# Attention and a mixture of experts in one kernel: an order of its own for the last five tiles, expert 0's low parts on GpSimd, and two early blocks from ten tiles in place of three from 13

## What was changed

- The step pipeline ends two steps after the last tile begins; what is left of tiles 11 to 15 is written out on each engine as `drain()`, in an order of its own. Tiles 14 and 15 have an `h` of their own (`h_late`), and the ranks of tiles 11 to 15 go to another PSUM bank.
- `SOON, SOON_TILES` go from 3, 13 to 2, 10: GpSimd loads the lists of two blocks and gathers their rows within `drain()`. Rows of `z2_rows` that tiles 10 to 15 will write are filled with zeros at the start.
- Expert 0's high parts are made on ScalarE in steps 5 to 7 and its low parts on GpSimd in steps 5 to 7 and 14 to 16.
- SyncE stores the rows of tiles 10 to 15 first and then their sums. GpSimd gathers the sums of the first two blocks (`soon_sums`) before the last three tiles' scatters, and waits for all sums first.

```diff
-SOON, SOON_TILES = 3, 13
+SOON, SOON_TILES = 2, 10
+FIRST_DUE = 2
+PADS = 16 * (1 + BATCH)
-FIRST_HIGH = {16: (0,), 17: (1,), 18: (2, 3), 19: (4, 5)}
-FIRST_LOW = {18: (0, 1), 19: (2, 3), 20: (4, 5)}
+FIRST_HIGH = {5: (0, 1), 6: (2, 3), 7: (4, 5)}
+FIRST_LOW = {5: (0,), 6: (1,), 7: (2,), 14: (3,), 15: (4,), 16: (5,)}
+STEPS_BEHIND = 2
...
+        def ranks_of(tile):
+            n = number(tile)
+            return bank[6][:, 0:EXPERTS] if isinstance(n, int) and n >= TILES + STEPS_BEHIND - LIST else ranks_ps
...
+            pipeline(sp, store, SOON_TILES, 0, 0)
+            sp.wait_ge(pad_out, PADS)
+            for n in range(SOON_TILES, TILES):
+                store_rows(tile(n))
+            for n in range(SOON_TILES, TILES):
+                store_sums(tile(n), acc_out)
...
+            def first_low(step):
+                for part in FIRST_LOW.get(step, ()):
+                    pool.wait_ge(hi_done, part + 1)
+                    nc.gpsimd.tensor_tensor(low(0, part), low(0, part).bitcast(F32), high(0, part).bitcast(F32),
+                                            ALU.subtract).then_inc(w_ready, 1)
...
+            def drain():                                  # GpSimd
+                t10, t11, t12, t13, t14, t15 = (tile(n) for n in range(TILES - 6, TILES))
+                sum_of(t12)
+                chosen_so_far(t11)
+                soon_lists()
+                scatter(t10)
+                chosen_so_far(t12)
+                soon_places()
+                gather_rows(0, 0)
+                root(1, t14, xf_done, TILES - 3)
+                root(3, t13, z2_done, TILES - 4)
+                root(1, t15, xf_done, TILES - 2)
+                gather_rows(1, 1)
+                sum_of(t13)
+                scatter(t11)
+                root(3, t14, z2_done, TILES - 3)
+                chosen_so_far(t13)
+                root(3, t15, z2_done, TILES - 2)
+                sum_of(t14)
+                sum_of(t15)
+                chosen_so_far(t14)
+                scatter(t12)
+                chosen_so_far(t15)
+                soon_sums()
+                for t in (t13, t14, t15):
+                    scatter(t)
...
+            def soon_sums():
+                pool.wait_ge(so_far_zero, 1)
+                pool.wait_ge(acc_soon, 16 * SOON_TILES)
+                pool.wait_ge(acc_out, 16 * (TILES - SOON_TILES))
+                for n in range(2):
+                    nc.gpsimd.tensor_copy(add_at[:, n, :], blk[:, n, 0:1]).then_inc(add_at_done, 1)
+                for n in range(2):
+                    wait_apart(pool, add_at_done, n + 1, pool_met)
+                    gather_sums(n)
...
+            def drain():                                  # VectorE, from the last tiles' second half on
...
+                mixed(t15)
+                mixed_stats(t15)
+                norm_moments(3, t15)
+                second_rows(t14)
+                listing(t13)
+                second_rows(t15)
+                choices(t14)
+                choices(t15)
+                listing(t14)
+                listing(t15)
...
+            def drain():                                  # TensorE
+                t11, t12, t13, t14, t15 = (tile(n) for n in range(TILES - 5, TILES))
+                pe.wait_ge(p_done, 2 * TILES)
+                weights_T(t15, 0).then_inc(pT_ps, 1)
+                z2_T(t12)
+                weights_T(t15, 1).then_inc(pT_ps, 1)
+                weights_T(t15, 2).then_inc(pT_ps, 1)
+                ranks(t11)
+                z_T(t13)
+                o_T(t14)
+                logits(t12)
+                all_weighted_values(t15)
+                ranks(t12)
+                projection(t14)
+                mixing(t13)
+                o_T(t15)
+                projection(t15)
+                z_T(t14)
+                mixing(t14)
+                z2_T(t13)
+                z_T(t15)
+                logits(t13)
+                mixing(t15)
+                ranks(t13)
+                z2_T(t14)
+                logits(t14)
+                z2_T(t15)
+                ranks(t14)
+                logits(t15)
+                ranks(t15)
```

More of the change, by code:

```diff
@@ L123, with tile @@
 LN1, XT, QK, PV, PROJ, LN2, MIX, LIST, SCATTER = range(9)
+def tile(n):
+    return Step(n // 2, n % 2, 2)
 def number_is(tile, n):
@@ L296, in xattn_moe @@
         x_sb = tile_sb("x_sb", [P, TILES, D])
+        xf, z, h, h_late = (tile_sb(n, [P, 2, D]) for n in ("xf", "z", "h", "h_late"))
         k_pair = tile_sb("k_pair", [P, BATCH, KD, PAIR, KEYS])
@@ L381, in of, with h_of @@
             return tensor[:, number(tile)]
+        def h_of(tile):
+            n = number(tile)
+            return h_late[:, n - TILES + 2, :] if isinstance(n, int) and n >= TILES - 2 else h[:, tile[1], :]
+        def ranks_of(tile):
+            n = number(tile)
+            return bank[6][:, 0:EXPERTS] if isinstance(n, int) and n >= TILES + STEPS_BEHIND - LIST else ranks_ps
         def late(tile):
@@ L490, in _, with store_rows, store_sums, store @@
             sp.dma_start(z2_rows[TOKENS:TOKENS + P, :], zeros[:, :]).then_inc(pad_out, 16)
+            for b in range(BATCH):
+                sp.dma_start(z2_rows[b * SEQ + SOON_TILES // BATCH * P:(b + 1) * SEQ, :].rearrange("(n p) d -> p n d", p=P),
+                             zeros[:, :].unsqueeze(1).to_broadcast([P, (TILES - SOON_TILES) // BATCH, D])).then_inc(pad_out, 16)
             sp.wait_ge(v_in, 32)
             sp.dma_start(low_cols(0, 0, WCOLS), experts[0]).then_inc(w_in, 16)
-            def store(t):
+            def store_rows(t):
                 sp.wait_ge(z2_done, number(t) + 1)
                 sp.dma_start(z2_tiles[t[0], t[1]], z2[:, t[1], :]).then_inc(z2_out[t[1]], 16)
+            def store_sums(t, landed):
                 sp.wait_ge(acc_done, number(t) + 1)
-                early = not isinstance(number(t), int) or number(t) < SOON_TILES
-                sp.dma_start(out_tiles[t[0], t[1]], of(x_sb, t)).then_inc(acc_soon if early else acc_out, 16)
-            pipeline(sp, store, SOON_TILES, TILES - SOON_TILES, 0)
+                sp.dma_start(out_tiles[t[0], t[1]], of(x_sb, t)).then_inc(landed, 16)
+            def store(t):
+                store_rows(t)
+                store_sums(t, acc_soon)
+            pipeline(sp, store, SOON_TILES, 0, 0)
[4 more added lines that the diff above has]
+                store_sums(tile(n), acc_out)
             sp.wait_ge(w_in, 16)
@@ L594, in root, with sum_of, chosen_so_far, scatter @@
                 nc.gpsimd.tensor_tensor(rstd[norm][:, par, 0:width], var_eps[norm][:, par, 0:width], half_neg[:, 0:width], ALU.pow).then_inc(rs[norm], 1)
+            def sum_of(t):
+                pool.wait_ge(h_done, number(t) + 1)
+                nc.gpsimd.tensor_tensor(of(x_sb, t), of(x1_sb, t), h_of(t), ALU.add).then_inc(acc_done, 1)
+            def chosen_so_far(t):
+                par = t[1]
+                pool.wait_ge(chosen_done, number(t) + 1)
+                wait_count(pool, rank_ps, number(t))
+                if isinstance(number(t), int):
+                    wait_count(pool, before_done, number(t))
+                nc.gpsimd.tensor_tensor(before[:, 1 - par, :], before[:, par, :], chosen[:, par, :], ALU.add).then_inc(before_done, 1)
+                if not late(t):
+                    wait_count(pool, listed[par], 16 * TOPK * t[0])
+                    pool.sem_inc(pool_met, 1)
+                nc.gpsimd.tensor_copy(pair_of(t)[:, :, 0], of(tokens, t)).then_inc(tok_done, 1)
+            def scatter(t):
+                wait_apart(pool, pair_done, number(t) + 1, pool_met)
+                for k in range(TOPK):
+                    nc.gpsimd.indirect_dma_start(
+                        lists, bass.IndirectOffsetOnAxis(ap=pos_of(t)[:, k:k + 1], axis=0),
+                        pair_of(t)[:, k, :], None, bounds_check=LIST_ROWS - 1).then_inc(listed[t[1]], 16)
+            def first_low(step):
[3 more added lines that the diff above has]
+                                            ALU.subtract).then_inc(w_ready, 1)
             def tiles(it):
@@ L598, in tiles @@
                 if within(t6, TILES):
[L600 to L601 removed]
+                    sum_of(t6)
                 if number_is(t0, 0):
@@ L607, in tiles @@
                 if within(t7, TILES):
[L608 to L617, removed]
-                if within(t8, TILES):
[L620 to L624, removed]
+                    chosen_so_far(t7)
+                if within(t8, TILES):
+                    scatter(t8)
+                if isinstance(number(it), int):
+                    first_low(number(it))
                 if within(t4, TILES):
@@ L674, in gather_sums @@
                     bounds_check=TOKENS - 1, oob_is_err=False).then_inc(read[par], 16)
[L676 to L684, removed]
+            def soon_sums():
[7 more added lines that the diff above has]
+                    gather_sums(n)
+            pipeline(pool, tiles, TILES, STEPS_BEHIND, SCATTER, spare=2)
+            drain()
```

(192 more changed lines are left out.)

196 lines of the change are left out of this document (70 added, 126 removed).

## The program it belongs to

```python
x = x + xattn(layernorm(x), ctx, ctx, mask)      # x: (2, 1024, 256), ctx: (2, 77, 256), 16 heads
y = layernorm(x)                                 # then the block below on y, with x added at the end
h = y + layer_norm(y, ln1) @ attn_w.T
t = layer_norm(h, ln2)                           # 2048 tokens of 256
top_vals, top_idx = top_k(t @ gate_w.T, 2)       # 2 of 8 experts
rw = softmax(top_vals)
out = sum over the two chosen e of rw_e * (silu(t @ gate_proj[e].T) * (t @ up_proj[e].T)) @ down_proj[e].T   # 1024 inner
x = x + h + out
```

## The kernel as it stood

| | |
|---|---|
| median of 3 runs | 567.76 us (567.63 to 569.0) |
| profiled execution, its own time | 565.05 us |
| its span | 563.4 us |
| TensorE busy over the span | 516.9 us, 92% |
| VectorE, ScalarE, GpSimd busy | 347.8, 261.2, 248.8 us |
| TensorE busy, 112 to 124 us (tiles in steady state) | 11.92 of 12 us, granted clock 1.00 |
| TensorE busy, 188 to 196 us (last tiles) | 4.26 of 8 us, granted clock 0.50 |
| TensorE busy, 196 to 204 us (last tiles) | 2.50 of 8 us, granted clock 0.50 |
| TensorE busy, 212 to 220 us (experts) | 8.00 of 8 us, granted clock 1.00 |

### One profiled run, no edit

The page is one execution under the profiler, slowest core; times in us unless marked ns, Lnnn a source line. Parts: engine busy times, 40 slices in busy tenths (PEclk is TensorE's granted clock), DMA queues, the critical chain, the costliest instruction groups (busy, mean ns, idle before and its releaser), DMA issues.

```text
span 563.4 us, 13755 instructions
## 1 busy us (share of the span) xinstructions
PE 516.9 (92%) x3389; PEld 445.6 (79%) x3390; DVE 347.8 (62%) x810; ACT 261.2 (46%) x524; POOL 248.8 (44%) x428
## 2 busy tenths in 40 slices
PE   5788999999988459999999999999999999999993
PEld 4566878888867248788888888898888888888882
DVE  3778888888877746343488366456434375477541
ACT  1545657575654332333476254345232363466420
POOL 4022456555456774464444435443543434422222
PEclk9799999999887659999999999999999999999998
DMA  7720010101000066611111565351162111440000
GB/s 255 241 92 20 20 39 20 38 19 37 19 29 30 24 164 189 206 58 48 40 37 37 172 198 192 100 206 37 38 207 87 42 37 37 153 149 30 20 16 27
DMA packets 21511, 48.06 MB, mean 85 GB/s; under 512 B 8336, under 2 KB 13202, under 8 KB 21347
## 3 DMA queue, kind: packets, MB, share of 16 engines
q1 hardware_dynamic: 12440, 34.00, 18.3%
q0 software_dynamic: 7360, 13.19, 7.8%
q10 hardware_dynamic: 1675, 0.46, 0.5%
HBM read 39.30 MB, written 9.39 MB: 86 GB/s over the span
## 4 chain that ended last, share of the span: by engine, by line
PE 74%; DVE 11%; issue 6%; ACT 3%; POOL 3%; DMA 2%; ACTq 1%; POOLq 0%; DVEq 0%; SPq 0%
PE psum L1379 18%; PE psum L1381 17%; PE psum L1380 17%; PE psum L1436 5%; PE psum L1249 4%; PE psum L1265 3%; DVE s_max L895 2%; DVE s_sb L901 2%; PE psum L1289 2%; PE psum L1244 2%; PE psum L1398 1%; PE psum L1330 1%; ACT tT L791 1%; POOL rstd L594 1%; DMA wk<-in_wkT 1%
## 5 line engine op out<-in xcount | busy, mean ns | idle before, releaser
L1379 PE MATMUL psum<-split_w,tb_hi 128*128 x288 | 117.9, 409 | 1.3 <-issue 0.8
L1381 PE MATMUL psum<-split_w,tb_lo 128*128 x288 | 113.7, 395 | 0.0
L1380 PE MATMUL psum<-split_w,tb_hi 128*128 x288 | 113.3, 394 | 0.0
L1189 DVE TENSOR_TENSOR aT_lo<-psum,aT_hi 128x512 fp32r<-128x512 f32 x72 | 46.3, 685 | 78.2 <-ACT aT_hi L845 78.2
L1379 PE MATMUL psum<-split_w,aT_hi 128*128 x288 | 84.4, 293 | 2.6 <-DVE aT_lo L1189 2.6
L1381 PE MATMUL psum<-split_w,aT_lo 128*128 x288 | 81.5, 283 | 0.0
L1380 PE MATMUL psum<-split_w,aT_hi 128*128 x288 | 81.4, 283 | 0.0
L708 POOL DMA_INDIRECT out_x<-o_sb,add_at x36 | 36.5, 1014 | 98.9 <-DVE o_sb L1179 90.5
L838 ACT ACTIVATE silu<-psum 128x512 f32<-128x512 f32 x36 | 21.6, 599 | 92.4 <-PE psum L1381 86.0
L1381 PEld LDWEIGHTS psum<-split_w,tb_lo 128*128 128x128 f32 x288 | 54.6, 190 | 12.2
L1379 PEld LDWEIGHTS psum<-split_w,tb_hi 128*128 128x128 f32 x288 | 54.8, 190 | 11.8 <-issue 1.9
(11 more groups left out here) (177 smaller groups left out, 961.1 us busy)
## 6 DMA issues: line engine op xcount, KB each, us to landing
split_w<-in_experts SPq DMA_DIRECT2D x28, 768.0 KB
split_w<-in_experts SPq DMA_DIRECT2D x1, 3072.0 KB
z_rows<-rows SPq DMA_DIRECT2D x16, 128.0 KB
out_x<-x_sb SPq DMA_DIRECT2D x16, 128.0 KB, 1.8
x_sb<-in_x SPq DMA_DIRECT2D x3, 512.0 KB, 8.1
blk<-lists POOLq DMA_DIRECT2D x36, 1.0 KB, 2.0
rows<-z_rows,gather_at POOLq DMA_INDIRECT x36, 3.0
so_far<-out_x,add_at POOLq DMA_INDIRECT x36
```

Of the source, the lines that this page charges most:

```text
L1189: nc.vector.tensor_tensor(aT_lo[:, 4 * half:4 * half + 4, :], bank[4 + half].rearrange("p (i t) -> p i t", i=4), aT_hi[:, 4 * half:4 * hal ...
L1379: nc.tensor.matmul(dst, hi, w_hi, start=first, stop=False)
L1380: nc.tensor.matmul(dst, hi, w_lo, start=False, stop=False)
L1381: return nc.tensor.matmul(dst, lo, w_hi, start=False, stop=last)
```

## On the chip

Change in run time: +2.0%.

The changed kernel takes 578.01 us (median of 4 runs, 572.82 to 581.41) against 567.69 us (median of 4): a ratio of 1.0204, 95% interval 1.0139 to 1.0269. It is slower by 10.3 us; 566.0 us was forecast. The profiled execution took 581.41 us, with a span of 579.7 us; it was the longest of the four.

A forecast was written before the change was run, and what follows sets the result against it. TensorE was taken to set the end from its first expert product on; that start moves from 206.3 to about 198, most is given back waiting for block 2, sum about -1.8 us: 566.0 us, 8 in 10 between 560.5 and 570.5.

The forecast's parts named there:

- the experts' start: TensorE's first expert product, after the last tiles: claimed to move from 206.3 to about 198.
- the run-down: Last tiles before the experts, TensorE mostly waiting: new order and low parts off VectorE (7.1 us) bring the experts forward.
- block 2: Rows claimed to land near 219.5, while TensorE asks at 212.3: a wait of about 7 us.
- the last choice of experts: Choice of the last tile, which released the ranks at 200.19: claimed about 6 us earlier.
- the wait of 3.06 us for the first block's rows: Before the first expert product: claimed to go, since the first block's rows are already there.
- the sum: Whole kernel: about -1.8 us, taking the likelier, shorter run-down.
- the low parts on GpSimd: Steps 14 to 16: claimed that they may add under 1 us.
- The strongest way to the other side: Block 2 comes at 223, the clock falls once more, and the time ends near 571 us; slower given 0.29.
- its two conditions: Either the last choice gains only 4 us, or weights starting earlier against the scatters slow their landing.

## Review

### Why the prediction was wrong

Forecast were 566.0 us, 1.8 us less than before: the experts' start about 8 us earlier, and most of that given back at their third block. The main cause of the 578.0 us: in the profiled executions the run-down as changed (new order, no low parts on VectorE, the first rows fetched early) is 7.0 us shorter, but the change pays 11.6 us for it at block 2 (the third block of the experts, counted from 0) and 6.2 us in steps 5 to 7, where GpSimd now makes low parts of expert 0's weights. The changed kernel takes 578.0 us, 10.3 us more than the kernel before. With both costs removed (three early blocks, the last scatters ahead of the gathers of sums, the low parts behind the roots of the layer norms in GpSimd's step and cut to 8 of 1024 columns) the kernel took 560.3 us against 566.2 us of the kernel before, measured beside it. That kernel leaves most of the low parts' work out, so it shows what they cost and is no replacement.

- The run-down was forecast nearly right: the last choice of experts was to come 6 us earlier, the wait of 3.06 us for the first block's rows was to go, and the first expert product was to come about 8 us earlier, at 198. From the last tile's scores to that product it took 42.6 us after and 49.7 us before, 7.0 us less: 4.3 us of it ahead of the last choice, 2.8 us behind it. That the product came at 209.1 us and not at 198 is mainly because the last tile's scores came 9.8 us later (3.3 us of this at the start, which are no part of the change).
- The step that failed first: the sum gave the low parts on GpSimd "under 1 us", in steps 14 to 16, and put steps 5 to 7 at nothing. For steps 14 to 16 it was right: tiles 12 to 15 took 28.8 us (29.4 before), for the low parts there stand beside reads of PSUM and a statistics instruction. But from tile 4's scores to tile 7's it took 36.8 us, against 30.6 before. In step 5 GpSimd stood 6.5 us for a high part that ScalarE makes at the end of its step, with the root of the layer norm, which VectorE's next instruction needs, queued behind, and TensorE waited 5.37 us (1.55 before); its granted clock was then 0.58 from 56 to 64 us (1.00 before). In step 7 a low part held up VectorE: an instruction of 128x256 took 2.01 us in place of 0.32.
- Both count, the wait and the holding up. With the low parts moved behind the roots these steps took 35.9 us, with the low parts cut to 8 columns in place 34.2, and with both (and the edits at block 2) 31.4. Moved behind the roots, five of the six stand beside VectorE's choice of experts: a cast of 2 columns took 2.37 us, and beside an instruction of 8 columns 0.20 us. The steps of tiles 12 to 15 became longer by 4.6 us, and the kernel took 581.3 us.
- The Trainium skill's page SBUF — State Buffer (SBUF: two separate sides) states that VectorE, in a two-port mode or with two inputs in SBUF, and GpSimd share a pair of ports that whichever starts first holds for its whole instruction, while the other waits. The 2.37 us beside a GpSimd instruction of 2.35 us agree. The Trainium skill's page GPSIMD Engine Reference (Engine selection) puts two-input elementwise work on GpSimd at about twice VectorE's time; the traces show 2360 against 1223 ns.
- Block 2: the mechanism was right, the size was not. It was forecast that block 2 would now wait for the tables, the last scatters and its list, for 7 us; TensorE waited 11.44 us. The sum carried over 18.2 us from the last choice to the list load, though it named the two gathers of sums put ahead of the scatters. It measured 22.3 us, and the 4 us more lie ahead of the last scatter, issued 13.0 us after the choice (9.0 before). With the scatters ahead of those gathers, as in the kernel before, it was 13.4 us; the wait was then 3.44 us and the kernel took 572.2 us. With three early blocks there was no wait.
- Because of this, even with the tiles on time, block 2's rows would have come near 225 us (235.0 less 9.8, an estimate), not 219.5, and TensorE would have passed that point 4.6 us late (11.6 less 7.0). The forecast gain would have failed on this term alone.
- The strongest way to the other side, 571 us, named the late block 2, and again not the early steps. Of its two conditions the first nearly came true, a last choice that gains only 4 us: it gained 4.3, counted from the last tile's scores. The second, scatters that land more slowly, did not: from the last scatter's issue to the list load it took 9.3 us, 9.2 before.

What stays open: how much of the 7.0 us each part of the changed run-down brings (the order, the low parts gone from VectorE, the early rows) was not separated. The kernel with three early blocks alone gained 4.4 us where its lost wait was 11.4 us. Its profiled run has a new wait of 3.85 us, TensorE behind VectorE behind a gather of sums; a further 1.8 us lie in tiles 7 to 12, in part at a lower granted clock, and whether those are the edit or the runs was not settled.

### What to carry to other kernels

That an engine has idle time does not make work moved to it free: ask what stands behind that work in its order, what it waits for there, and whom it holds up while it runs. Work that is brought forward for a start that comes earlier needs the next pieces brought forward too: count from the new start to the second and third use, with the chain (choice, scatter, landing, list, gather) priced in its new order. And where two delays hide a gain, both have to be taken away before the whole gain can be seen.

### What the runs showed of the hardware

- A GpSimd elementwise instruction of 128x1024 with both inputs in SBUF held VectorE's cast of 128x2 for 2.37 us (0.20 us beside a GpSimd instruction of 128x8), and an instruction of 128x16 took 2.22 us beside one (0.60 us as a rule). Reads from PSUM beside such an instruction were not held up (0.80 us for 128x616, as elsewhere).
- The granted clock of a busy TensorE differed between executions in the same part of the program: from 106 to 116 us it was 0.83 in the profiled run with three early blocks (TensorE busy 9.94 of 10 us, and 15.28 of the 16 us before) and 1.00 in that of the changed kernel (9.84 of 10 us, and 14.77 of 16); full speed is 2.4 GHz, the lower level 1.2, and 0.83 is a mean over the stretch. The runs of the changed kernel spread over 8.6 us, with mean clocks of 0.938 in the longest and 0.954 in the shortest.
